# Blocks in the order 15, 14, 13, 1, 12, 11, 0, 10 ... 2, in a kernel of attention and a mixture of experts

## The edit

The order of the blocks becomes 15, 14, 13, 1, 12, 11, 0, 10 ... 2. Block 15 is scored at steps 0 to 15, one unit a step, while the pairs are transposed two steps ahead of their unit; its products begin at step 20, behind its last scores. A pair's layer norm comes two steps ahead of its transposes (five before). Blocks 1 and 0 stand in the middle: their maximum is transposed right behind their scores, and their routing comes three steps later than that of other blocks. All blocks take the two output banks in turn. The matmuls that spread a block's maximum over the partitions come ahead of the step's scores, not behind them.

```diff
-ORDER = (0, 1) + tuple(range(NP2 - 1, 1, -1))
+ORDER = (15, 14, 13, 1, 12, 11, 0) + tuple(range(10, 1, -1))
 BIG = ORDER.index(NP2 - 1)
-SEQ = (0, 1, NP2 - 1) + tuple(range(2, NP2 - 1))
+SEQ = (NP2 - 1,) + tuple(range(NP2 - 1))
 AT = {p: j for j, p in enumerate(SEQ)}
 LEAD, SUB_AHEAD, EXP_AHEAD, LOW_AHEAD = 5, 3, 2, 1
 SLOTS = 21
...
 def steps_of_units():
-    scores = [u if PLACE[u] < BIG else u + 2 for u in range(NU)]
+    scores = list(range(NU))
     products = []
     for u in range(NU):
         k = PLACE[u]
...
 PV_AT = {s: u for u, s in enumerate(PV_STEP)}
 SC_AT = {s: u for u, s in enumerate(SC_STEP)}
-T_STEP = [None, None, 0] + [p + 4 for p in range(2, NP2 - 1)]
-V_STEP = [None, 1, 3, 8, 9, 10, 11, 13, 14, 15, 16, 18, 19, 20, 21, 23]
-X_STEP = [None] * 4 + [s - 5 for s in T_STEP[4:]]
-MAX_STEP = [PV_STEP[first(k)] - 4 for k in range(NP2)]
+T_STEP = [None, None] + [j - 2 for j in range(2, NP2)]
+V_STEP = [None, 1, 2, 3, 5, 6, 7, 9, 10, 11, 13, 14, 15, 16, 17, 18]
+X_STEP = [None] * 4 + [s - 2 for s in T_STEP[4:]]
+MAX_STEP = [SC_STEP[last(k)] + 1 if ORDER[k] < 2 else PV_STEP[first(k)] - 4 for k in range(NP2)]
+SPREAD_STEP = [PV_STEP[first(k)] - 3 for k in range(NP2)]
 OUT_STEP = [PV_STEP[last(k)] + 1 for k in range(NP2 - 1)]
-STAT_STEP = [8, 12] + [s + 1 for s in OUT_STEP[BIG:NP2 - 2]]
-L_STEP = [8, 14] + [s + 1 for s in OUT_STEP[BIG:NP2 - 2]]
-X2_STEP = [10, 15] + [s + 2 for s in OUT_STEP[BIG:NP2 - 2]]
-R_STEP = [11, 16] + [s + 3 for s in OUT_STEP[BIG:NP2 - 2]]
+def routed(behind, behind_small):
+    return [s + (behind_small if ORDER[k] < 2 else behind) for k, s in enumerate(OUT_STEP[:NP2 - 2])]
+STAT_STEP = routed(1, 4)
+L_STEP = routed(1, 4)
+X2_STEP = routed(2, 5)
+R_STEP = routed(3, 6)
 COPY_STEP = R_STEP[TAB] + 3
-Q_STEP = [None, None, 2, 20] + [next(s for s in range(SC_STEP[first(k - 1)] + 1, STEPS) if s - 1 not in R_STEP)
-                                for k in range(BIG + 2, NP2)]
-assert all(Q_STEP[k] < SC_STEP[first(k)] - 1 for k in range(BIG + 2, NP2))
+Q_STEP = [None, 14] + [next(s for s in range(SC_STEP[first(k - 1)] + (ORDER[k - 1] > 1), STEPS) if s - 1 not in R_STEP)
+                        for k in range(2, NP2)]
+assert all(Q_STEP[k] < SC_STEP[first(k)] for k in range(1, NP2))
 def ring_slots():
...
                     pe.wait_ge(v_done, AT[pair_of(u)] + 1)
                 if i == 0:
-                    pe.wait_ge(logit_ready, k if k <= BIG else k - 1)
-                    if k == BIG + 1:
+                    if k > 1:
+                        pe.wait_ge(logit_ready, k - 1)
+                    if k == 1:
                         pe.wait_ge(v_done, NP2)
-                        pe.wait_ge(slots_ready, BIG)
                 pe.wait_ge(p_done, u + 1)
                 for j in range(2):
                     if i == 0:
...
             queries(0)
             pe.wait_ge(wstage_sb, 3)
             values(0)
-            queries(1)
             for s in range(END):
                 for p in at_step(V_STEP, s):
...
                     queries(p)
                 if s == COPY_STEP:
                     spread_tables(0)
+                for k in at_step(SPREAD_STEP, s):
+                    spread_max(k)
                 if s in SC_AT:
                     scores(SC_AT[s])
                 for k in at_step(MAX_STEP, s):
                     transpose_max(k)
-                for k in at_step(MAX_STEP, s - 1):
-                    spread_max(k)
                 for j in at_step(T_STEP, s):
                     take(x_bank, (xt_done, j + 1))
                     transpose_x(j, ps_x)
...
             normalise(3)
             q_high(0)
             v_high(0)
-            q_high(1)
             act.wait_ge(dump_ready, 16)
             act.wait_ge(digit_ready, 4)
...
                     v_high(j)
                 for k in at_step(Q_STEP, s):
                     q_high(k)
-                for k in at_step(MAX_STEP, s - 1):
+                for k in at_step(SPREAD_STEP, s):
                     save_max(k)
                 u = unit_ahead(s, LOW_AHEAD)
                 if u is not None:
...
                 for b in at_step(X2_STEP, s):
                     x2_normalise(b)
                     gate_exp(b)
-                for j in at_step(X_STEP, s - 3):
+                for j in at_step(X_STEP, s - 1):
                     normalise(j)
                 for n in at_step(W1_STEP, s - W1_WAIT):
                     w1_high(n)
...
             def attention_out(k):
                 b = ORDER[k]
                 dve.wait_ge(pv_done, last(k) + 1)
+                if k > 0:
+                    dve.wait_ge(logit_ready, k)
                 V.reciprocal(inv_sum[:], ps_o[k][:, :, VL:VL + 1]).then_inc(inv_done, 1)
                 dve.wait_ge(inv_done, k + 1)
                 dve.wait_ge(res_loaded[k % 2], 16 * (k // 2 + 1))
...
             low(wb_lo[:, :, 0:D], to3(ps_b, D), wb_hi[:, :, 0:D]).then_inc(wstage_sb, 1)
             q_low(0)
             v_low(0)
-            q_low(1)
             dve.wait_ge(consts_ready, 1)
             dve.wait_ge(digit_ready, 1)
             V.tensor_tensor(digit, digit, ident[:, 0:FTP].rearrange("p (r u) -> p r u", u=FU), ALU.mult
```

## The program it belongs to

```python
x = L0_attn_in_features                          # (1, 4096, 256)
def attn(x):
    Q, K, V = x @ Wq.T, x @ Wk.T, x @ Wv.T
    s = einsum('bqd,bkd->bqk', Q, K) / sqrt(256)
    s = where(tril, s, -inf)
    return einsum('bqk,bkd->bqd', softmax(s), V) @ Wo.T
x = x + attn(layernorm(x))
def ffn(h):                                      # top 2 of 8 experts, hidden 512
    probs = softmax(h @ Wg); top_vals, top_idx = top_k(probs, 2)
    top_vals = top_vals / sum(top_vals)
    return sum over the two experts of top_vals * (relu(h @ W1[e] + b1[e]) @ W2[e] + b2[e])
x = x + ffn(layernorm(x))
```

## The kernel as it stood

| what | value |
|---|---|
| median of 3 runs | 778.26 us (775.01 to 780.81) |
| the profiled execution's own time / its span | 780.97 us / 779.2 us |
| PE busy, share of the span | 730.2 us, 94% |
| DVE busy | 563.0 us, 72% |
| ACT busy | 416.7 us, 53% |
| POOL busy | 293.1 us, 38% |
| PE in the first six slices of 40 (19.5 us each), tenths | 6 7 8 9 8 9 |
| mean granted clock of PE | 0.982 |

### Its profile

One profiled execution on the slowest core, in us unless ns is written; L12 is line 12 of the kernel. 1 busy time (PEld: TensorE's weight loads), 2 busy tenths in 40 slices (PEclk: granted clock), 3 DMA queues, 4 the chain that ended last, 5 costly groups with the idle time before them and its releaser, 6 DMA issues.

```text
span 779.2 us, 18177 instructions
## 1 busy us (share of the span) xinstructions
PE 730.2 (94%) x5534; PEld 694.9 (89%) x5535; DVE 563.0 (72%) x1429; ACT 416.7 (53%) x837; POOL 293.1 (38%) x452
## 2 busy tenths in 40 slices
PE   6789899999999999999999998779989999999994
PEld 6688899999999999999998998669978998999894
DVE  3588467787777877878778888767767666666663
ACT  4368566665665666666566665524343434343431
POOL 6155500022131504143234244625656444344443
PEclk9999999999999999999999999899999999999998
DMA  9100202211011201111221512834455644444443
GB/s 297 56 15 28 69 29 82 82 56 56 15 42 42 68 15 43 55 55 35 62 70 42 202 45 87 266 122 66 95 79 110 119 80 73 78 77 72 77 68 41
DMA packets 48302, 59.79 MB, mean 77 GB/s; under 512 B 4960, under 2 KB 41568, under 8 KB 47968
## 3 DMA queue, kind: packets, MB, share of 16 engines
q1 hardware_dynamic: 32752, 37.26, 15.9%
q0 software_dynamic: 14656, 21.00, 14.9%
q10 hardware_dynamic: 816, 0.53, 0.2%
HBM read 32.53 MB, written 26.25 MB: 75 GB/s over the span
## 4 chain that ended last, share of the span: by engine, by line
PE 67%; DVE 11%; POOL 6%; issue 6%; DMA 4%; ACT 3%; POOLq 1%; DVEq 0%; SPq 0%; ACTq 0%
PE ps L541 43%; PE ps L648 6%; PE ps L652 6%; PE ps L650 6%; PE ps L773 4%; DVE pair_max L1068 2%; DMA out<-y_sb,xf 2%; PE ps L611 2%; DVE ring_lo L1023 2%; POOL xg_rows L1531 1%; DVE ring L1094 1%; DVE x L1109 1%; DVE stat L1120 1%; POOL x_rstd L1493 1%; DMA xg_rows<-start 1%
## 5 line engine op out<-in xcount | busy, mean ns | idle before, releaser
L648 PE MATMUL ps<-v_hi,p_hi 128*128 128x266 f32 x528 | 157.5, 298 | 14.9 <-DVE ring_lo L1023 13.1
L1561 POOL DMA_INDIRECT out<-y_sb,xf x71 | 111.0, 1563 | 131.8 <-ACT y_sb L989 73.4
L541 PE MATMUL ps<-q_lo,xt_hi 128*128 128x256 f32 (+1 forms) x544 | 154.2, 283 | 0.0
L541 PE MATMUL ps<-q_hi,xt_lo 128*128 128x256 f32 (+1 forms) x544 | 154.1, 283 | 0.0
L541 PE MATMUL ps<-q_hi,xt_hi 128*128 128x256 f32 (+1 forms) x544 | 154.0, 283 | 0.0
L652 PE MATMUL ps<-v_hi,ring_lo 128*128 128x266 f32 x528 | 152.8, 289 | 0.0
L650 PE MATMUL ps<-v_lo,p_hi 128*128 128x264 f32 x528 | 152.2, 288 | 0.0
L1023 DVE TENSOR_TENSOR ring_lo<-ring,p_hi 128x512 fp32r<-128x512 f32 (+1 forms) x136 | 91.2, 670 | 48.2 <-ACT p_hi L882 48.1
L648 PEld LDWEIGHTS ps<-v_hi,p_hi 128*128 128x128 f32 x528 | 101.6, 192 | 18.7 <-DVE ring_lo L1023 14.7
L866 ACT COPY ring<-ps 128x512 f32<-128x512 f32 (+1 forms) x136 | 78.1, 575 | 66.1 <-PE ps L541 66.0
L541 PEld LDWEIGHTS ps<-q_hi,xt_lo 128*128 128x128 f32 x544 | 104.4, 192 | 0.0
(11 more groups left out here) (209 smaller groups left out, 1673.4 us busy)
## 6 DMA issues: line engine op xcount, KB each, us to landing
xf<-xg_rows SPq DMA_DIRECT2D x71, 130.0 KB, 2.4
w_lo<-in_L_ffn_W SPq DMA_DIRECT2D x16, 512.0 KB, 3.9
x<-in_L_attn_in_features SPq DMA_DIRECT2D x16, 256.0 KB, 2.8
out<-x SPq DMA_DIRECT2D x16, 256.0 KB, 2.3
ring<-in_L_attn_in_features SPq DMA_DIRECT2D x14, 256.0 KB, 7.1
b_sb<-in_L_ffn_b SPq DMA_DIRECT2D x1, 2048.0 KB, 8.6
out<-y_sb,xf POOLq DMA_INDIRECT x71, 3.9
xg_rows<-start POOLq DMA_DIRECT2D x1, 1040.0 KB, 7.2
```

The costliest lines, as they stand in the source:

```text
L541: ins = nc.tensor.matmul(dst, a, b, start=start and k == 0, stop=stop and k == n - 1, skip_group_check=not check)
L648: nc.tensor.matmul(ps_o[k][:, j], hi, v_hi[:, kt], start=i == 0 and n == 0, stop=False, skip_group_check=True)
L1561: G.indirect_dma_start(out=out, out_offset=bass.IndirectOffsetOnAxis(ap=xf[:, u, C_TOK:C_TOK + 1].bitcast(U32), axis=0), in_=y_sb[:, u], i ...
```

## Timing with the edit

Slower: a run takes 0.89% more time than it did.

| what | before | after |
|---|---|---|
| median of 7 runs, us | 778.26 (775.01 to 780.81) | 785.23 (783.63 to 787.11) |
| ratio of after to before, 95% interval | | 1.0089 [1.0062, 1.0116] |
| the profiled execution's own time / its span, us | 780.97 / 779.2 | 785.95 / 784.2 |
| PE busy, us | 730.2 (94%) | 732.0 (93%) |
| DVE busy, us | 563.0 (72%) | 564.5 (72%) |

The kernel became slower by 0.9%. The engines do the same work as before; what changed is where TensorE stands and at what clock it runs.

The account below looks back on a forecast made before the run. With matmuls unchanged, only TensorE's idle time and clock could move the time; the opening held some 15 us. Terms -5.8 - 1 + 2 + 1 + 1 - 1 = -3.8 us gave 774.5 us, between 766 and 781.

Parts of the forecast that it names:

- The waits of blocks 0 and 1 in the opening go, 5.8 us: Opening: three TensorE waits on these blocks' chains vanish as the chains move to the full stage, 2.6 + 1.7 + 1.5 us.
- One more us for the tighter layer norm: Opening: layer norm two steps ahead instead of five leaves its chain over VectorE, GpSimd and ScalarE little slack, 1 us more.
- Two us more at the transfer that starts near 19 us: Opening: TensorE stands longer until the transfer lands at 26.5 us, lacking block 1's queries to fill time, 2 us more.
- About 1 us of clock comes back in the opening: From 20 to 100 us: of 3.2 us lost to a granted clock of 0.96, perhaps 1 us returns.
- The opening in sum: Opening: the forecast's wait terms together, 5.8 us less, 1 and 2 us more, so 2.8 us less of waits.
- Blocks 1 and 0 in the middle cost 1 us: Full stage, 100 to 400 us: two more block changes where TensorE idles 2 us in 300, 1 us more.
- The maximum spread ahead of the scores wins 1 us at the end: From 400 to 520 us: TensorE idles 14.8 us behind a busy VectorE; the earlier spread may win 1 us.
- The way to a slower kernel was a pace set by layer norm, 787 us: Sixteen scoring steps: 0.8 us more each adds 13 us, giving 787 us; slower by over 1% had chance 0.09.

## Review

### Why the prediction was wrong

The forecast was no change to a small gain: 774.5 us, between 766 and 781, from a sum of -3.8 us. Measured were 785.23 us, 7.0 us more than the 778.26 of before. The main cause is the routing of block 0 in the middle of the kernel. TensorE's matmul for its rank (each token's place in the list of its expert) waited 3.4 us at 340 us, because GpSimd worked its list off in order and had the scatter of the block before it (four indirect DMAs, 332.7 to 338.1 us) ahead of block 0's masks; TensorE's granted clock was then 0.5 until about 347 us, 3.3 us more. With the normalisation and the rank of block 0 alone put two steps later, the wait and the low clock were gone and the kernel took 779.24 us, 1.0008 [0.9992, 1.0024] of the time before: 6.0 of the 7.0 us.

The trace agrees with what the Trainium skill, PSUM — Partial Sum Buffer, Engine vs sequencer instructions, says of GpSimd, that its queue is strictly first in, first out: the scale of block 0 starts at 338.14 us, right behind the last scatter, and its masks follow at 339.70 us, although their inputs from VectorE were there by 334.8 us.

Step by step:

- *The waits of blocks 0 and 1 in the opening go, 5.8 us.* Right: the 2.6, 1.7 and 1.5 us that TensorE waited before are in no row after.
- *One more us for the tighter layer norm.* Too small: the waits for normalised pairs grew from nothing to 4.2 us, and those for the low parts of the values, which stand behind the normalisation in ScalarE's list, from 1.9 to 5.1 us. The opening gave back some 7 us of waits by this. One step more for layer norm didn't free it: the first wait fell to 0.9 us, the second rose to 6.8, and the kernel took 788.21 us.
- *Two us more at the transfer that starts near 19 us.* Too large, by the two kernels with the same opening (one with the rank of block 0 later, one with the scatters behind the masks): TensorE waited 2.5 + 0.6 us there in one and 1.2 + 1.0 in the other, against 1.9 us before, so 1.2 and 0.3 us more. In the profiled execution of the changed kernel it doesn't show: TensorE ran at a granted clock of 0.51 from 12 to 22 us there and came late to this point.
- *About 1 us of clock comes back in the opening.* From 20 to 100 us the granted clock was 0.98 after 0.96, 1.6 us; but the granted clock of 0.51 between 12 and 22 us took 0.49 x 10 = 4.9 us of clock in this execution. The two others with the same opening had their low clock between 26 and 35 us (0.62 in the mean) and between 28 and 32 us (0.57). This term can be lost by chance.
- *The opening in sum.* Forecast were 2.8 us less of waits (5.8 less, 1 and 2 more). The listed waits of TensorE up to 120 us, without the one for the first transfer, fell from 13.1 us to 9.3, and to 10.8 and 9.2 in the two others with this opening. That the sum came out near is luck: layer norm cost more than was put down, and shorter waits that weren't counted went too.
- *Blocks 1 and 0 in the middle cost 1 us.* This is the step that failed. It counted two more block changes by the stage's average idle time, 2 us in 300, and didn't ask how far apart their routing lies. Block 10, in whose steps block 0 is routed, took 39.67 us instead of 32.20; block 12, in whose steps block 1 is routed, took 41.40 us instead of 38.03, with 2.8 us of waits for VectorE near 260 us, of which 1.7 went when the scatters stood behind the masks. That is 10.8 us where 1 was put down.
- *The maximum spread ahead of the scores wins 1 us at the end.* It won nothing that can be seen: blocks 9, 8, 7, 6 and 5 take 30.63, 26.83, 25.59, 22.33 and 20.38 us after, and 30.63, 26.86, 25.62, 22.34 and 20.39 before.
- *The way to a slower kernel was a pace set by layer norm, 787 us.* The time came close to that, by another way.

With the scatters of the two blocks ahead moved behind the masks of blocks 1 and 0 in GpSimd's list, the kernel took 778.68 us, so that without the scatters in the way the time would have stayed as it was, inside the forecast range. The 3.8 us that were hoped for weren't there even then. By the traces, what the fuller opening wins goes into what is left at the short blocks: with the scatters moved, the kernel is 2.9 us ahead of the one before when blocks 15 to 11, 1 and 0 are done (317.34 against 320.21 us), although block 12 took 39.46 us instead of 38.03; block 10 takes 34.71 us instead of 32.20, and 0.4 us of the lead are left. How much a wholly free place for blocks 1 and 0 would give wasn't tried.

### What to carry to other kernels

Moving a short piece of work from a poor stage into a full one takes its latency chain along: look on every engine with an in-order list at what stands ahead of it there, above all at long issues like a scatter, and give the consumer on the busiest engine as many steps as that list needs. A stage with 1% of idle time says nothing on that, as its average holds no such piece. Where a wait of TensorE brings a low clock, it is to be counted with it: here 3.4 us of waiting cost 6.8.

### What the runs showed of the hardware

TensorE's granted clock was 1.0 or 0.5 of its full rate, or a mean of the two where a stretch holds both, so 2.4 or 1.2 GHz. It fell in the wait of 3.42 us at 340 us, as it did in or right behind waits of 2.6 and 2.8 us in the kernel before (at 85 and 499 us), while the waits of 1.7 us at 262 and 424 us in the kernel after were followed by a full clock. The Trainium skill, TensorE: Matmul & The Clock Gate, What's actually happening, names these two rates as its two states, and idle time as what brings the lower one; the rows here agree.

In the opening the clock differed between executions with the same list of work: 0.79 in the mean of the first 24 us in one (it fell in a wait of 1.4 us for a normalised pair), 1.00 in two others. A difference of some 3 to 5 us in one profiled opening shows nothing of a change.

A scatter of one block took GpSimd 5.4 us in four indirect DMAs, 1.0 to 1.4 us each with 0.3 us between them (332.72 to 338.08 us in the kernel after), and nothing else in its list moved meanwhile.
